# A low-rank FFN in four row and column groups, and GpSimd's waits for two upper parts

### What does this kernel compute?

```python
def _L1_ffn_ref(x, U1, V1, b1, U2, V2, b2):      # x: tokens x 128
    P = jnp.einsum('bsd,dr->bsr', x, U1)          # rank 32
    H = jax.nn.gelu(jnp.einsum('bsr,rf->bsf', P, V1) + b1)   # 512 wide
    Q = jnp.einsum('bsf,fr->bsr', H, U2)          # rank 32
    return jnp.einsum('bsr,rd->bsd', Q, V2) + b2

x = _layernorm(x + _L1_attn_ref(x, L1_attn_w_qkv, L1_attn_w_out), axis=-1)
x = _layernorm(x + _L1_ffn_ref(x, L1_ffn_U1, L1_ffn_V1, L1_ffn_b1, L1_ffn_U2, L1_ffn_V2, L1_ffn_b2), axis=-1)

# layer 0 attention, before the softmax
q = proj(Wq) * mod
k = proj(Wk) * mod
scores = jnp.einsum('bhid,bhjd->bhij', q, k) / math.sqrt(D)
```

### What was edited?

In the low-rank FFN, U1 is loaded four times side by side, so that the rank values stand on all 128 partitions, four copies of 32; V1 is loaded as four pieces of 32 rows, one for each copy. The four hidden products use the four row groups, each with its own bank, and the four narrowing products the four column groups, with the partial sums kept apart on 128 partitions. V2 is loaded four times, one copy under the other, so that the widening product adds the four partial sums; the bias is a product of a row of ones with b2 ahead of it, in the same accumulation. The rows of ones that ScalarE wrote fall away. In step 0 the two halves of the hidden products and of the GELUs stand at other slots of the attention's tail. In the first attention, GpSimd's `split` waits for the first upper part before its first subtract and for the second before its second; before, it waited for both ahead of the first.

```diff
--- before.py
+++ after.py
@@ -144,11 +144,12 @@
     bv3 = sb("bv3", [P, P])
 
 
-    u1 = sb("u1", [P, RANK])
-    v1 = sb("v1", [RANK, HID])
+    u1 = sb("u1", [P, 4, RANK])
+    v1 = sb("v1", [P, P])
     b1 = sb("b1", [P, 4])
     u2 = sb("u2", [P, 4, RANK])
-    v2 = sb("v2", [RANK + 1, P])
+    v2 = sb("v2", [P, P])
+    b2 = sb("b2", [1, P])
 
 
     q3, k3 = ([sb_r(f"{n}3_{i}", [P, PAIRS3, TOK]) for i in range(2)] for n in "qk")
@@ -328,7 +329,7 @@
                "pv_full", "pv_evac", "rec", "rstd_ready", "zeroed", "ones"],
         "f0": ["a_full", "a_evac", "v_full", "v_evac", "out_full", "resid", "w_upper", "w_lower", "x_upper", "x_lower",
                "h_upper", "h_lower"],
-        "f1": ["a_full", "a_evac", "ones_evac", "h_full", "h_evac", "out_full", "resid"],
+        "f1": ["a_full", "a_evac", "h_full", "h_evac", "out_full", "resid"],
         "a2": ["a_full", "a_evac", "s_full", "max_done", "exp_done", "rec", "t_full", "t_evac", "c_full", "c_evac",
                "ct_full", "ct_evac", "out_full", "b_done", "resid"],
         "f2": ["g_full", "g_evac", "u_full", "u_evac", "scaled", "h_upper", "h_lower", "y_full", "yT_evac", "out_full", "resid",
@@ -509,13 +510,15 @@
                 load("a1", aw[1][:, :, :], d["L1_attn_w_qkv"].rearrange("k (j n) -> k j n", j=3))
                 load("a1", wo[1][:, :], d["L1_attn_w_out"])
             if g == 7:
-                load("f1", u1[:, :], d["L1_ffn_U1"])
-                load("f1", v1[:, :], d["L1_ffn_V1"])
+                load("f1", u1[:, :, :], d["L1_ffn_U1"].rearrange("k (a r) -> k a r", a=1).broadcast_to([P, 4, RANK]))
+                for c in range(4):
+                    load("f1", v1[c * RANK:(c + 1) * RANK, :], d["L1_ffn_V1"][:, c * P:(c + 1) * P])
                 load("f1", b1[:, :], d["b1_columns"])
             if g == 8:
                 load("f1", u2[:, :, :], d["L1_ffn_U2"].rearrange("(c p) n -> p c n", p=P))
-                load("f1", v2[0:RANK, :], d["L1_ffn_V2"])
-                load("f1", v2[RANK:RANK + 1, :], d["L1_ffn_b2"].rearrange("(a n) -> a n", a=1))
+                for c in range(4):
+                    load("f1", v2[c * RANK:(c + 1) * RANK, :], d["L1_ffn_V2"])
+                load("f1", b2[:, :], d["L1_ffn_b2"].rearrange("(a n) -> a n", a=1))
             if g == 9:
                 load("a2", aw[2][:, :, :], d["L2_attn_qkv_wT"].rearrange("k (j n) -> k j n", j=3))
                 load("a2", wo[2][:, :], d["L2_attn_out_wT"])
@@ -610,10 +613,10 @@
         def split(s, g):
 
             b, j = divmod(g, GROUPS)
-            pool.wait_ge(*at(s, "upper", 2 * g + 2))
             if g >= 2 * GROUPS:
                 pool.wait_ge(*at(s, "st_full", 2 * (g - 2 * GROUPS + 1)))
             for j_ in range(2):
+                pool.wait_ge(*at(s, "upper", 2 * g + j_ + 1))
                 pool.tensor_tensor((q_p, k_p)[j_][:, 2 * j:2 * j + 2, b % 2 * S:(b % 2 + 1) * S], turned[g % 2][:, j_:4:2, :],
                                    upper[:, 2 * j_:2 * j_ + 2, :], op=ALU.subtract).then_inc(s["split"], 1)
 
@@ -715,7 +718,7 @@
 
         act.sem_inc(common["xT_ready"], 1)
         act.sem_inc(sems["f0"]["a_evac"], 4)
-        act.sem_inc(sems["f1"]["h_evac"], 2)
+        act.sem_inc(sems["f1"]["h_evac"], 4)
         act.sem_inc(sems["a2"]["ct_evac"], 1)
         act.sem_inc(sems["a2"]["exp_done"], 2)
         act.sem_inc(sems["f2"]["g_evac"], 2)
@@ -895,28 +898,25 @@
 
             def narrow(i):
                 act.wait_ge(s["a_full"], (1, 3)[i])
-                act.copy(pR[i][0:RANK, :], bank[3 * i][0:RANK, :]).then_inc(s["a_evac"], 1)
+                act.copy(pR[i], bank[6][:, :]).then_inc(s["a_evac"], 1)
 
             def gelu(i, c):
                 act.wait_ge(*W(s, "h_full", i, 4, c + 1))
-                act.activation(hL[i][:, c, :], bank[1 + c % 2][:, :], ACT.Gelu_apprx_tanh, bias=b1[:, c:c + 1])\
+                act.activation(hL[i][:, c, :], bank[c][:, :], ACT.Gelu_apprx_tanh, bias=b1[:, c:c + 1])\
                     .then_inc(s["h_evac"], 1)
 
             def narrow_out(i):
                 act.wait_ge(s["a_full"], (2, 4)[i])
-                act.copy(qR[i][0:RANK, :], bank[6 + i][0:RANK, :]).then_inc(s["a_evac"], 1)
+                act.copy(qR[i], bank[7][:, :]).then_inc(s["a_evac"], 1)
 
             narrow(0)
             slot(NG)
             gelu(0, 0)
             gelu(0, 1)
             slot(NG + 1)
-            for q in qR:
-                act.activation(q[RANK:RANK + 1, :], tabq0[RANK:RANK + 1, 0:2, :].rearrange("p a s -> p (a s)"), ACT.Copy,
-                               scale=0.0, bias=1.0).then_inc(s["ones_evac"], 1)
+            slot(NG + 2)
             gelu(0, 2)
             gelu(0, 3)
-            slot(NG + 2)
             narrow_out(0)
             slot(NG + 3)
             take_xT(s, 1)
@@ -1403,38 +1403,38 @@
 
             def narrow(i):
                 pe.wait_ge(*W(s, "xT_ready", i, 1, 2))
-                pe.matmul(bank[3 * i][0:RANK, :], u1[:, :], xT[:, :], start=True, stop=True).then_inc(s["a_full"], 1)
-
-            def hidden(i, c):
+                pe.matmul(bank[6][:, :], u1[:, :, :].rearrange("p c r -> p (c r)"), xT[:, :], start=True, stop=True)\
+                    .then_inc(s["a_full"], 1)
+
+            def hidden(i):
                 pe.wait_ge(s["a_evac"], (1, 3)[i])
-                pe.wait_ge(*W(s, "h_evac", i, 4, c + 1))
-                pe.matmul(bank[1 + c % 2][:, :], v1[:, c * P:(c + 1) * P], pR[i][0:RANK, :], start=True, stop=True)\
-                    .then_inc(s["h_full"], 1)
+                pe.wait_ge(*W(s, "h_evac", i, 4, 4))
+                for c in range(4):
+                    pe.matmul(bank[c][:, :], v1[c * RANK:(c + 1) * RANK, :], pR[i][c * RANK:(c + 1) * RANK, :],
+                              start=True, stop=True).then_inc(s["h_full"], 1)
 
             def narrow_out(i):
                 for c in range(4):
-                    pe.wait_ge(*W(s, "h_evac", i, 4, 2 + c + 1))
-                    ins = pe.matmul(bank[6 + i][0:RANK, :], u2[:, c, :], hL[i][:, c, :], start=(c == 0), stop=(c == 3))
+                    pe.wait_ge(*W(s, "h_evac", i, 4, 4 + c + 1))
+                    ins = pe.matmul(bank[7][c * RANK:(c + 1) * RANK, :], u2[:, c, :], hL[i][:, c, :], start=True, stop=True)
                 ins.then_inc(s["a_full"], 1)
 
             def widen(i):
 
                 pe.wait_ge(s["a_evac"], (2, 4)[i])
-                pe.wait_ge(s["ones_evac"], i + 1)
                 pe.wait_ge(*W(s, "resid", i, 1, 1))
+                pe.matmul(bank[4].rearrange("p (t c) -> p t c", t=TPI), ones_r[0:1, :].bitcast(F32),
+                          b2.rearrange("p (a c) -> p a c", a=1).broadcast_to([1, TPI, P]), start=True, stop=False)
                 for t in range(TPI):
-                    ins = pe.matmul(bank[4][:, t * P:(t + 1) * P], qR[i][0:RANK + 1, t * P:(t + 1) * P], v2[:, :],
-                                    start=True, stop=True)
+                    ins = pe.matmul(bank[4][:, t * P:(t + 1) * P], qR[i][:, t * P:(t + 1) * P], v2[:, :],
+                                    start=False, stop=(t == TPI - 1))
                 ins.then_inc(s["out_full"], 1)
 
 
             narrow(0)
             slot(NG)
-            hidden(0, 0)
-            hidden(0, 1)
+            hidden(0)
             slot(NG + 1)
-            hidden(0, 2)
-            hidden(0, 3)
             slot(NG + 2)
             narrow_out(0)
             slot(NG + 3)
@@ -1442,8 +1442,7 @@
             widen(0)
             turn_x(s, 1)
             narrow(1)
-            for c in range(4):
-                hidden(1, c)
+            hidden(1)
             narrow_out(1)
             widen(1)
             turn_x(*after("f1", STEPS - 1))
```

### What did one profiled run look like?

The page is one execution under the profiler, slowest core; times in us unless marked ns, Lnnn a source line. Parts: engine busy times, 40 slices in busy tenths (PEclk is TensorE's granted clock), DMA queues, the critical chain, the costliest instruction groups (busy, mean ns, idle before and its releaser), DMA issues.

```text
span 795.5 us, 10469 instructions; the slowest of 8 cores (788.4 to 795.5 us)
## 1 busy us (share of the span) xinstructions
PE 679.9 (85%) x3720; PEld 479.4 (60%) x3720; DVE 517.3 (65%) x998; ACT 392.4 (49%) x687; POOL 230.8 (29%) x186
## 2 busy tenths in 40 slices
PE   5799879997999888576999999596475999999995
PEld 3555547875666432353776677364353788878884
DVE  5877735344588422567767666898966876687664
ACT  3577776452687633353555456573331533333330
POOL 3145641101000011344763665143686000000000
PEclk9999989998599986797999999799788899999998
DMA  2221000000000080000000000750000000000000
GB/s 61 68 72 36 20 1 1 1 0 1 2 2 4 1 223 9 0 2 0 1 0 1 1 0 1 218 155 1 0 1 0 1 1 1 1 13 1 1 1 13
DMA packets 22821, 18.24 MB, mean 23 GB/s; under 512 B 3321, under 2 KB 21458, under 8 KB 22770
## 3 DMA queue, kind: packets, MB, share of 16 engines
q1 hardware_dynamic: 22770, 17.58, 8.0%
HBM read 16.92 MB, written 0.52 MB: 22 GB/s over the span
## 4 chain that ended last, share of the span: by engine, by line
PE 64%; DVE 17%; ACT 6%; issue 6%; POOL 4%; DMA 1%; SPq 0%; POOLq 0%; DVEq 0%; ACTq 0%
PE banks L1342 14%; PE banks L1375 5%; PE banks L1791 5%; PE banks L1780 5%; PE banks L1618 4%; DVE xres L1910 4%; PE banks L1800 3%; PE banks L1252 3%; PE banks L1199 3%; PE banks L1211 3%; PE banks L1235 2%; ACT early L773 2%; PE banks L1697 2%; DVE mid L2319 2%; DVE max L2317 2%
## 5 line engine op out<-in xcount | busy, mean ns | idle before, releaser
L1342 PE MATMUL banks<-xTr,early_r 128*128 128x512 f32 (+1 forms) x368 | 108.0, 413 | 6.8 <-DVE early L2233 6.8
L1957 DVE TENSOR_REDUCE neg_max<-banks 128x2 f32<-128x512 f32 x128 | 82.4, 687 | 34.4 <-PE banks L1211 33.9
L687 POOL TENSOR_TENSOR early<-early 128x512 f32<-128x512 f32 (+1 forms) x48 | 71.4, 1510 | 55.1 <-DVE early L2233 30.8
L1342 PEld LDWEIGHTS banks<-xTr,early_r 128*128 128x128 f32 (+1 forms) x368 | 68.5, 190 | 29.4 <-DVE early L2233 7.2
L598 POOL TENSOR_TENSOR rstd<-mv,epsc 128x4 f32<-128x4 f32 x12 | 2.4, 198 | 261.5 <-DVE mv L1905 261.5
L773 ACT ACTIVATE early<-banks 128x512 f32<-128x512 f32 x128 | 68.2, 582 | 5.1 <-PE banks L1235 4.9
L2240 DVE TENSOR_TENSOR early_r<-early,wg_upper 128x512 fp32r<-128x512 f32 (+2 forms) x52 | 43.9, 850 | 35.5 <-ACT wg_upper L1014 35.5
L1199 PE MATMUL banks<-xT,aug 128*128 128x256 f32 x192 | 57.5, 430 | 2.3 <-ACT xT L737 1.2
L1109 ACT ACTIVATE mid<-banks,early 128x512 f32<-128x512 f32 x32 | 22.0, 688 | 74.6 <-PE banks L1342 71.2
L1211 PE MATMUL banks<-k_p,q_p 64*128 64x256 f32 (+1 forms) x256 | 35.4, 356 | 19.2 <-DVE neg_max L1957 10.9
L1910 DVE TENSOR_SCALAR xres<-r,mv,rstd 128x128 f32<-128x128 f32 x48 | 44.6, 1007 | 11.0 <-POOL rstd L600 11.0
(11 more groups left out here) (267 smaller groups left out, 1564.0 us busy)
## 6 DMA issues: line engine op xcount, KB each, us to landing
early<-in_L_ffn_h_wT SPq DMA_DIRECT2D x8, 256.0 KB, 3.0
early<-in_L_ffn_W SPq DMA_DIRECT2D x2, 1024.0 KB
early<-in_L_ffn_Wg SPq DMA_DIRECT2D x2, 1024.0 KB
early<-in_L_ffn_Wl SPq DMA_DIRECT2D x2, 1024.0 KB
mid<-in_L_ffn_Wg SPq DMA_DIRECT2D x1, 1408.0 KB, 9.3
mid<-in_L_ffn_Wu SPq DMA_DIRECT2D x1, 1408.0 KB, 13.0
mid<-in_L_ffn_Wd SPq DMA_DIRECT2D x2, 512.0 KB, 13.4
early<-in_L_ffn_W SPq DMA_DIRECT2D x2, 512.0 KB
```

The lines of the kernel that those rows point to most:

```text
L687: pool.tensor_tensor(h, h, share2[0:n, j % 2, :], op=ALU.mult).then_inc(s["scaled"], 1)
L1342: ins = pe.matmul(to, w[a], x[:, b, :], start=(k == 0), stop=(k == 2))
L1957: dve.tensor_reduce(neg_max[:, g % 2, :, hh], bank[2 + hh % 2].rearrange("p (q n) -> p q n", q=2), AX.X, ALU.max, negate=True).then_inc(s[ ...
```

### How long did it take before?

| | |
|---|---|
| time, median of 3 runs | 797.91 us (797.63 to 797.92) |
| the profiled execution's own time | 797.35 us |
| span of its slowest core (7) | 795.5 us; the cores take 788.4 to 795.5 |
| TensorE matmul busy | 679.9 us, 85% of the span |
| VectorE busy | 517.3 us, 65% |
| ScalarE busy | 392.4 us, 49% |
| GpSimd busy | 230.8 us, 29% |
| chain that ended last | PE 64%, DVE 17%, ACT 6%, issue 6%, POOL 4% |

### What was expected?

TensorE alone on the low-rank FFN's chain, and its waits for GpSimd's k_p split in the first attention, were taken to set the end. Savings of 5.3 + 4.7 + 3.5 = 13.5 us gave 785.5 us, range 780.5 to 791.

### What happened to the run time?

The kernel now needs 1.7% less time.

| | before | changed |
|---|---|---|
| time, median | 797.91 us | 784.41 us (783.41 to 786.14) |
| ratio | | 0.9834, 95% interval 0.9808 to 0.9861 |
| spans of the eight cores | 788.4 to 795.5 us | 776.2 to 783.5 us |
| TensorE matmul busy | 679.9 us | 666.5 us |

The time fell by 13.5 us, and lies within the range given.

What follows compares the result with a forecast made beforehand.

Steps and rivals of the forecast that it cites:

- three savings: Low-rank FFN step 1, 5.3 us net of the bias; its step 0, 4.7 us; first attention, 3.5 us.
- that of step 1: Low-rank FFN, first hidden product to narrowing end: 13.07 us becomes about 6.4, saving 6.7; net 5.3 after the bias product.
- the price: Low-rank FFN: four products side by side costed as two instructions of 0.73 to 0.90 us each, 1.5 to 1.8 us.
- where the next wait ends last: Caveat on the 13.5 us sum: some may come back at an unnamed later wait; no size given.
- The forecast's own terms for step 1: Low-rank FFN: about 1.9 + 4 x 0.69 + 1.7 = 6.4 us instead of 13.07; bias adds about 1.3; net 5.3 saved.
- The way to a slower kernel: Low-rank FFN row groups run serially, half clock lasts into the next attention, losing several microseconds: about 800 us; slower, chance 0.04.

### Why was the prediction right, and where its terms were off?

The prediction put the time at 785.5 us (780.5 to 791); it is 784.41. It rested on a sum of 13.5 us from three savings, and the time fell by 13.5. The mechanisms of the savings were right, but that the total agrees to a tenth is luck: all three savings were forecast too small (that of step 1 before its losses), the largest loss was left out, and these cancel.

**The main cause.** The low-rank FFN has, in each of its two steps of 512 tokens, four hidden products (rank 32 to 512), GELU, and four narrowing products (512 down to 32). Running these small f32 products side by side shortened that FFN by 8.6 us (38.0 to 29.4 on the median core), and letting GpSimd start its first subtract early shortened the first attention by 4.1 us (104.5 to 100.3). With the FFN's products put back one after the other, in the new order and banks, the FFN took 38.0 us again; with GpSimd's wait put back, the first attention ended at 104.6 us again and the kernel took 790.21 us. No other stretch changed by more than 0.3 us on the median core. With the FFN's products put back, the time came out at 790.66 us and not near 793.8 (the time before less 4.1), since later stretches that were not edited came out shorter too. Why is open, so the 8.6 us are shown in the FFN's own stretch and not in the time alone.

**GpSimd's wait.** The prediction said that TensorE loses 4.1 us in eight waits for the second subtract, that starting the first one early moves it by more than any of these waits, and counted 3.5 us. It was 4.1. The mechanism was right and shown: TensorE's waits for it fell from 4.1 us to 0.5, and came back (4.0 us) with the old wait. Before, the two subtracts, one after the other, had 33% of the chain that ended last in that stretch; with the change all but 1.28 us of them left it.

**The hidden products.** The prediction costed four products side by side at 1.5 to 1.8 us, from instructions of 0.73 to 0.90 us. They took 1.14 us on seven of the eight cores. The step that failed is the price: those durations were taken at a granted clock of mostly 1.2 GHz (0.72 and 0.55 of full speed in the two steps), while on these seven cores both steps with the change ran at 2.4 GHz until the narrowing ended. So step 1 went from 12.7 to 4.7 us from its first hidden product to the end of the narrowing, a saving of 8.0 where 6.7 was forecast. On the slowest core 1.16 us went by to the first GELU (1.9 forecast), the four GELUs took 2.42 us (2.8) and the narrowing ended 1.10 us behind them (1.7). Step 0 saved 6.4 where 4.7 was forecast; with the products one after the other in the new order and banks it still took 1.0 less than before, so that much is not from running side by side. On the one core that stood at 1.2 GHz in step 1, the hidden products took 2.09 us and the step 6.2, close to the 6.4 forecast. With the hidden products alone put one after the other, TensorE went back to the lower clock during the stretch on every core (0.50 to 0.72 in step 1) and the FFN took 34.1 us.

At the full clock, the eight serial instructions took 3.69 us and the eight side by side 1.14, a factor of 3.2. The Trainium skill, page "TensorE: Matmul & The Clock Gate", section "Measured speedup vs the span model", gives 3.07 for four row tiles of 512 columns. The traces here come out 5% above it.

**The narrowing products.** The prediction counted them as part of the saving. In the changed kernel they add nothing: with the narrowing put back into one column group, the FFN took 28.9 us and the kernel 781.95, no slower than the change. Step 1 did get shorter by four column groups (8.4 us with one, 4.7 with four; the hidden products ran at the lower clock in the first, 2.09 us against 1.14), but ScalarE's copy behind it was not free to start. Where the copy waits for nothing, they count in the FFN: 28.9 us with one column group, and 23.9 with four when the next FFN's cast is moved behind the copy. The times do not tell these two apart (781.95 and 781.20 us). Without the row groups the FFN took 34.1 us with the column groups and 38.0 with neither, which the times do not show either (791.90 and 790.66 us).

**What the prediction left out: a load that was early enough before.** ScalarE's program has the cast of the next FFN's weights ahead of the copy of the narrow values. Before, those weights had landed over 7 us before it got there (core 7). With the change it arrives earlier than the weights, and the copy starts 3.4 us on the median core behind a narrowing product that is done. The prediction only said that some gain may come back "where the next wait ends last", and did not name it. TensorE idled 5.3 us on the slowest core, and the bias and widening behind then ran at 1.2 GHz: 4.7 us from the copy to the end of the widening, against 1.8 before, where 1.3 us more were forecast for the bias. With the cast moved behind the copy, the wait and the lower clock went away, the copy and widening took 2.9 us (so the bias costs 1.1 at the full clock), the FFN took 23.9 us and the kernel 781.20. So this loss is 5.5 us in the FFN; the time shows 3.2 of it.

**The sum.** The forecast's own terms for step 1 (13.06 us less 6.4, less 1.3) give 5.4 and not 5.3, a slip of 0.1 us. Forecast for the FFN: 4.7 in step 0 and 5.3 net in step 1, 10.0 in all. Measured: 6.4 in step 0, 8.0 in step 1 and 0.8 ahead of it, less 3.4 of waiting and 2.9 in the widening, less 0.3 at the handover, 8.6. With 4.1 from the first attention that is 12.7 of the 13.5 us; the remainder is less than the stretch between the two differs from core to core (169.8 to 175.6 us).

**The way to a slower kernel** that was named, row groups that run one after the other and a half clock on into the next attention, did not come. The row groups do run together. The lower clock did come behind the idle time, but the next attention's stretch took 58.7 us before and after.

### What carries over to other kernels?

Before pricing a product from its row, look at the granted clock of that stretch, and price it at both levels: a change that shortens a stretch may also move it to the other level. When a step gets several microseconds shorter, list what the engines behind it wait for in program order, loads for later layers first: one that was early by less than the gain becomes the new wait, and moving it behind the work on the chain can be worth more than the last part of the change. Two parts of one change that shorten the same stretch are to be undone one at a time as well as together, since in the FFN here the column groups alone gave 3.9 us, the row groups alone 9.1 and both together 8.6.

### What was not expected of the hardware?

TensorE stood at 1.2 GHz while it was almost always busy: in step 1 of before it was busy with matmuls for 13.05 of 13.10 us at a granted clock of 0.55, and with the hidden products put one after the other for 9.88 of 9.90 us at 0.50, each on the slowest core. With the same products side by side it was busy for 3.91 of 4.70 us at 1.00 on the slowest core; one core of the eight ran that step at 0.53. A high busy share in the rows was thus no sign of the full clock. What in these serial products goes with the lower clock was not tried.
